# The exponentials of an attention block, turned by DMA in fp16 halves instead of by TensorE in fp32

## The chip, the core and the metric

The kernel runs on one core of a Trainium2 chip. The core has five engines that run their own instruction lists and meet only at semaphores: TensorE (PE, matrix products and 128x128 transposes, writes PSUM), VectorE (DVE), ScalarE (ACT), GpSimd (POOL, which here works on SBUF alone) and SyncE (SP, which issues the DMAs). The metric is the device time of one execution in microseconds.

## What is computed

```
x  = x + layernorm(attention(layernorm(x)))          # 16 batches of 512 rows, 128 wide
x  = x + layernorm(ffn(layernorm(x)))

attention(x): scores = (x*w_lhs) @ (x*w_rhs).T       # 512 x 512 per batch
              softmax(scores, axis=2) @ x
ffn(x):       h = silu(x @ W1.T * s1) * (x @ W2.T * s2)   # 512 hidden
              h = gelu(h @ H1.T * sh1); h = gelu(h @ H2.T * sh2)
              h @ W3.T * s3
```

## The kernel before

All data are fp32, and precision is kept by splitting each operand of a product into a rounded part ("hi") and the rest ("lo"), so that a product is hi·hi + hi·lo + lo·hi. For the exponentials the two parts are fp16, as for the normalized rows `xn` with which they are multiplied; everywhere else they are fp32r.

Sixteen batches go through a software pipeline in steps. In step i the batch i+1 is normalized and turned (`prep`), batch i has its scores, softmax and attention product (`att`), batch i-1 gets its residual sum and is turned for the FFN (`mid`), batch i-2 is in the FFN's layers (`ffn`), and batch i-3 has its last layer and its output (`tail`). `start` holds the batches 0 and 1 ahead of the loop, `finish` the last two FFNs; 14 steps lie between. The order of the work on each engine is written out by hand in each engine's `step`, `start` and `finish`.

The part that the change touches is the way of the exponentials, for each batch in four blocks j of 128 rows. `scores` (PE) fills one of two score banks; `row_max` (DVE) takes the row extreme; `softmax` (ACT) writes `exps[:, j, :]`, 128x512 fp32 in SBUF; `turn_e` (PE, through `turn`, L282) transposes it in four pieces into the PSUM bank `eT_bank`; `high_e` (ACT, L610) rounds that bank to fp16 as `eT_hi`; `low_e` (DVE, L777) takes the difference as `eT_lo`; `attend` (PE, L277) multiplies the turned halves with `xn` into `mix_bank`. `eT_bank` is one bank, so a turn waits until the difference of the block before has been taken; the FFN's last layer writes into the same bank under the name `w3_bank`.

In the FFN `gated` (DVE, L805) multiplies the two halves of the first layer into `h_full`; `high_A` (DVE, L813) rounds it to `hA_hi` and `low_A` (DVE) takes the difference.

GpSimd works through a list of short dependent operations: for each of the four layer norms, `rstd` (four operations on 128x4, one of them a power, L1083), then `normalize_x`, `normalize_x1`, `shift_x1` or `shift_x` in four pieces of 128x128; and `high_xn`, one 128x512 cast. In a step the list runs: `high_xn(a)`; `rstd` and `normalize_x` of `prep`; `rstd` and `shift_x1` of `tail`; `rstd` and `normalize_x1` of `mid`; `scaled_eps`, `rstd` and `shift_x` of `att`. On PE, `turn_x(prep)` waits for `xn` and `turn_x2(mid)` for `x2n`; PE's list is in order, so all that stands behind such a turn waits too. SP's list is in order as well; it issues four loads and stores of 256 KB and the output in a step.

## Time and profile before

| | before |
|---|---|
| time, median of 3 runs | 543.9 us (542.62 to 545.62) |
| span of the profiled execution | 548.2 us |
| one step in the steady part (profile) | 31.67 us |
| PE, DVE, ACT, POOL busy in such a step | 29.60, 26.47, 23.96, 17.89 us |
| PE idle in it | 2.06 us: 1.80 ahead of `turn_x2`, 0.26 ahead of `turn_x` |

The profile is of one further execution, whose span (first to last instruction) is given; the table of runs gives the time of the others. In the profile's rows a line number names the instruction's place in the kernel, "idle" is the engine's idle time just before the instruction and the arrow names what ended it. PE's matmuls overlap one another, so their cost is better read from one start to the next than from their durations.

### The profile page before, as it was taken

What the parts mean: (1) busy time and instruction counts of PE and PEld (TensorE: products, weight loads), DVE (VectorE), ACT (ScalarE), POOL (GpSimd) and SP (SyncE); (2) the same over time, 40 slices, a digit from 0 to 9 for tenths busy, and PEclk for the clock granted to TensorE, in tenths of its full rate; (3) what the DMA queues carried; (4) which work ended last, traced back from release to release, by engine and by line L of the source; (5) the groups of instructions that cost most, each with busy time, mean ns of one, the idle gap of its engine ahead of it and who ended that gap; (6) DMA issues with size and microseconds to landing.
All of it is one profiled execution on the core that took longest, in us unless ns stands there. A gap on an engine that the chain in (4) does not pass through costs nothing.

```text
span 548.2 us, 10143 instructions
## 1 busy us (share of the span) xinstructions
PE 485.0 (88%) x2818; PEld 386.8 (71%) x2818; DVE 430.9 (79%) x1160; ACT 393.2 (72%) x657; POOL 283.5 (52%) x568
## 2 busy tenths in 40 slices
PE   0765999999899989989898998989899998999992
PEld 0544777777777768777786877777777776877781
DVE  2873969889797978879697987969698797878762
ACT  3673777878697777868686786878678686875861
POOL 5364143837555472755547384655638365255332
PEclk9977999999999999999999999999999999999997
DMA  7010010100302020020202011020201102020111
GB/s 269 19 50 13 20 59 1 62 37 0 97 0 96 0 96 0 18 77 0 96 0 96 0 40 56 0 96 0 96 0 57 38 0 77 1 77 2 38 39 38
DMA packets 12549, 24.13 MB, mean 44 GB/s; under 512 B 1520, under 2 KB 1520, under 8 KB 12528
## 3 DMA queue, kind: packets, MB, share of 16 engines
q1 hardware_dynamic: 12528, 23.87, 12.6%
q8 instruction: 11, 0.18, 0.1%
q14 instruction: 10, 0.08, 0.0%
HBM read 11.28 MB, written 4.19 MB: 28 GB/s over the span
## 4 chain that ended last, share of the span: by engine, by line
PE 42%; POOL 30%; issue 14%; DVE 9%; ACT 2%; POOLq 2%; DMA 0%; DVEq 0%; SPq 0%
PE hid_bank L353 13%; PE hid_bank L277 10%; POOL x2n L1100 6%; PE score_bank L277 5%; POOL ln_x_rstd L1083 5%; PE mix_bank L277 5%; PE eT_bank L375 5%; POOL xn L1100 4%; POOL w_raw L1095 3%; POOL ln_y_rstd L1083 3%; POOL ln_x_shift L1088 2%; PE score_bank L282 2%; DVE hA_lo L777 2%; POOL ln_y_var_eps L1079 2%; POOL ln_x_scaled_mean L1085 2%
## 5 line engine op out<-in xcount | busy, mean ns | idle before, releaser
L628 ACT ACTIVATE w_raw<-hid_bank,columns 128x512 f32<-128x512 f32 x128 | 88.7, 693 | 25.6 <-PE hid_bank L353 21.0
L353 PE MATMUL hid_bank<-hA_hi,w_hi 128*128 128x512 f32 x256 | 104.6, 409 | 0.4 <-DVE w_raw L805 0.4
L353 PE MATMUL hid_bank<-hB_hi,w_hi 128*128 128x512 f32 x256 | 104.7, 409 | 0.0
L353 PE MATMUL hid_bank<-hA_lo,w_hi 128*128 128x512 f32 x256 | 101.0, 395 | 0.0
L353 PE MATMUL hid_bank<-hB_lo,w_hi 128*128 128x512 f32 x256 | 100.9, 394 | 0.0
L618 ACT ACTIVATE w_raw<-hid_bank,columns 128x512 f32<-128x512 f32 x64 | 43.6, 684 | 40.2 <-PE hid_bank L277 40.2
L777 DVE TENSOR_TENSOR hC_lo<-w_raw,hC_hi 128x512 fp32r<-128x512 f32 x64 | 45.7, 716 | 22.7 <-ACT hC_hi L629 22.6
L610 ACT CAST eT_hi<-eT_bank 128x512 f16<-128x512 f32 x64 | 37.9, 593 | 33.1 <-PE eT_bank L282 32.6
L1079 POOL TENSOR_SCALAR ln_x_var_eps<-ln_x_mean_var 128x4 f32<-128x4 f32 x32 | 9.5, 297 | 99.3 <-DVE ln_x_mean_var L790 98.0
L277 PE MATMUL hid_bank<-x2T_hi,w_hi 128*128 128x512 f32 x128 | 54.5, 426 | 3.7 <-issue 3.2
L805 DVE SCALAR_TENSOR_TENSOR w_raw<-hid_bank,columns,w_raw 128x512 f32<-128x512 f32 x64 | 47.7, 745 | 11.8 <-ACT w_raw L618 11.8
L353 PEld LDWEIGHTS hid_bank<-hA_hi,w_hi 128*128 128x128 f32 x256 | 48.2, 188 | 12.0 <-DVE w_raw L805 1.2
L353 PEld LDWEIGHTS hid_bank<-hB_hi,w_hi 128*128 128x128 f32 x256 | 48.2, 188 | 9.6
L353 PEld LDWEIGHTS hid_bank<-hB_lo,w_hi 128*128 128x128 f32 x256 | 48.3, 189 | 9.3
L777 DVE TENSOR_TENSOR hB_lo<-w_raw,hB_hi 128x512 fp32r<-128x512 f32 x64 | 45.7, 713 | 11.5 <-ACT hB_hi L629 11.5
L353 PEld LDWEIGHTS hid_bank<-hA_lo,w_hi 128*128 128x128 f32 x256 | 48.3, 189 | 8.8
L604 ACT ACTIVATE exps<-score_bank,neg_max 128x512 f32<-128x512 f32 x64 | 43.9, 687 | 13.7 <-DVE neg_max L795 10.9
L277 PE MATMUL hid_bank<-x2T_lo,w_hi 128*128 128x512 f32 x128 | 51.2, 400 | 2.5 <-issue 2.5
L777 DVE TENSOR_TENSOR eT_lo<-eT_bank,eT_hi 128x512 f16<-128x512 f32 x64 | 43.6, 681 | 4.4 <-ACT eT_hi L610 4.3
L282 PE MATMUL eT_bank<-ident,exps 128*128 128x128 f32 x256 | 40.1, 280 | 7.3 <-ACT exps L604 3.9
L277 PE MATMUL mix_bank<-xn_hi,eT_hi 128*128 128x128 f16 x256 | 46.3, 222 | 0.2 <-DVE eT_lo L777 0.2
L277 PE MATMUL mix_bank<-xn_hi,eT_lo 128*128 128x128 f16 x256 | 45.9, 220 | 0.0
(85 smaller groups left out, 1229.3 us busy)
## 6 DMA issues: line engine op xcount, KB each, us to landing
x_in<-x_dram SPq DMA_DIRECT2D x16, 256.0 KB, 2.8
x_res<-x_dram SPq DMA_DIRECT2D x16, 256.0 KB, 2.7
x_all<-x SPq DMA_DIRECT2D x16, 256.0 KB, 2.3
x_tail<-x_all SPq DMA_DIRECT2D x16, 256.0 KB, 2.8
out_dram<-w_raw SPq DMA_DIRECT2D x16, 256.0 KB, 2.0
w_raw<-weights_dram SPq DMA_DIRECT2D x5, 512.0 KB, 5.9
w_raw<-weights_dram SPq DMA_DIRECT2D x1, 256.0 KB, 7.3
columns<-columns_dram SPq DMA_DIRECT2D x1, 9.5 KB, 2.4
```

The lines of the kernel that those rows point to most:

```text
L277: mm = nc.tensor.matmul(out, lhs, rhs, start=(n == 0), stop=(n == len(pairs) - 1))
L282: mm = nc.tensor.transpose(bank[:, t * P:(t + 1) * P], src[:, t * P:(t + 1) * P], ident[:, :])
L353: mm = nc.tensor.matmul(hid_bank[m][:, :], lhs, rhs, start=(k == 0 and n == 0), stop=(k == K - 1 and n == len(pairs) - 1))
L375: mm = nc.tensor.matmul(w3_bank[:, :], lhs, rhs, start=(k == 0 and n == 0), stop=(k == K - 1 and n == len(pairs) - 1))
L604: nc.scalar.activation(exps[:, j, :], score_bank[j % 2][:, :], ACT.Exp, bias=neg_max[:, j:j + 1], scale=-1.0, accum_out=row_sum[:, j:j + 1 ...
L610: nc.scalar.copy(eT_hi[:, j, :, :].rearrange("p t s -> p (t s)"), eT_bank[:, :]).then_inc(eT_hi_ready, 1)
L618: nc.scalar.activation(gate[:, m % 2, :], hid_bank[2 * (m % 2)][:, :], ACT.Silu, scale=columns[:, S1 + m:S1 + m + 1]).then_inc(gate_ready, 1)
L628: nc.scalar.activation(h_full[:, m, :], hid_bank[m][:, :], ACT.Gelu, scale=scale)
L777: return nc.vector.tensor_tensor(out, a, b, ALU.subtract)
L805: nc.vector.scalar_tensor_tensor(h_full[:, m, :], hid_bank[2 * (m % 2) + 1][:, :], columns[:, S2 + m:S2 + m + 1], gate[:, m % 2, :], ALU.m ...
L1083: nc.gpsimd.tensor_tensor(norm.rstd[:, :], norm.var_eps[:, :], minus_half[:, :], ALU.pow).then_inc(norm.chain, 1)
L1100: op = nc.gpsimd.tensor_scalar(out[:, t, :], src[:, t, :], norm.rstd[:, t:t + 1], norm.shift[:, t:t + 1], ALU.mult, ALU.add)
```

## The change

- `turn_e` moves from PE to SP: the block's two fp16 halves, side by side in a new SBUF tile `e_split` (128 rows, 2x512), are turned by one DMA transpose into `eT` (128x8x128).
- `high_e` moves from ACT to POOL: it casts `exps[:, j, :]` (SBUF) to fp16, where it rounded the turned bank (PSUM) before. `low_e` stays on DVE and now reads two SBUF tiles.
- `high_A` moves from DVE to ACT.
- `eT_bank` goes; the bank is `w3_bank` alone, and two waits for it go.
- The lists of all engines are written anew around these moves. On SP `store(g)` goes to the end of a step, behind the four transposes, and `load_x_res` ahead of them. In `start` the order of PE is changed so that `scores(1, 0)` and `scores(1, 1)` come ahead of `attend(0, 0)`, and `attend(1, 0)` and `attend(1, 1)` come behind `turn_x2(0)`.

```diff
--- before.py
+++ after.py
-        eT_hi = sb("eT_hi", [P, T, T, P], f16)
-        eT_lo = sb("eT_lo", [P, T, T, P], f16)
+        e_split = sb("e_split", [P, T, 2, S], f16)
+        eT = sb("eT", [P, T, 2, T, P], f16)
...
+            def turn_e(a, j):
+                sp.wait_ge(e_lo_ready, a * T + j + 1)
+                apart(sp)
+                wait_free(sp, pv_done, T, a, j + 1 - T)
+                apart(sp)
+                sp.dma_start_transpose(eT[:, j, :, :, :].rearrange("p h t s -> p (h t) s"),
+                                       e_split[:, j, :, :].rearrange("p h s -> p (h s)")).then_inc(eT_landed[j], 16)
...
-            def turn_e(b, j):
-                pe.wait_ge(exp_done, b * T + j + 1)
-                if j == 0:
-                    wait_free(pe, yT_ready, 1, b, -2)
-                wait_free(pe, eT_lo_ready, T, b, j)
-                turn(eT_bank, exps[:, j, :], eT_turned)
...
             def attend(b, j):
...
-                pe.wait_ge(eT_lo_ready, b * T + j + 1)
+                pe.wait_ge(eT_landed[j], b * 16 + 16)
...
             def softmax(b, j):
                 act.wait_ge(max_ready, b * T + j + 1)
-                wait_free(act, eT_turned, T, b, j + 1 - T)
+                wait_free(act, e_lo_ready, T, b, j + 1 - T)
...
-            def high_e(b, j):
-                act.wait_ge(eT_turned, b * T + j + 1)
-                wait_free(act, pv_done, T, b, j + 1 - T)
-                nc.scalar.copy(eT_hi[:, j, :, :].rearrange("p t s -> p (t s)"), eT_bank[:, :]).then_inc(eT_hi_ready, 1)
+            def high_A(b, m):
...
+                nc.scalar.copy(hA_hi[:, m, :], h_full[:, m, :]).then_inc(hA_hi_ready, 1)
...
             def low_e(b, j):
-                dve.wait_ge(eT_hi_ready, b * T + j + 1)
-                minus(eT_lo[:, j, :, :].rearrange("p t s -> p (t s)"), eT_bank[:, :],
-                      eT_hi[:, j, :, :].rearrange("p t s -> p (t s)")).then_inc(eT_lo_ready, 1)
+                dve.wait_ge(e_hi_ready, b * T + j + 1)
+                minus(e_split[:, j, 1, :], exps[:, j, :], e_split[:, j, 0, :]).then_inc(e_lo_ready, 1)
...
+            def high_e(b, j):
+                pool.wait_ge(exp_done, b * T + j + 1)
+                apart(pool)
+                wait_free(pool, eT_landed[j], 16, b, 0)
+                apart(pool)
+                nc.gpsimd.tensor_copy(e_split[:, j, 0, :], exps[:, j, :]).then_inc(e_hi_ready, 1)
```

GpSimd's list in a step (here the second, which the loop's steps repeat), from `high_xn` to the first piece of `normalize_x`; `ln_x_rstd` and the like are the small tiles of `rstd`. Before:

```order
L1114 CAST xn_hi<-xn 128x512 [waits xn_ready,pv_done]
L1079 TENSOR_SCALAR ln_x_var_eps<-ln_x_mean_var 128x4 [waits ln_x_mean_var_done]
L1083 TENSOR_TENSOR ln_x_rstd<-ln_x_var_eps,minus_half 128x4 [waits ln_x_chain]
L1085 TENSOR_TENSOR ln_x_scaled_mean<-ln_x_mean_var,ln_x_rstd 128x4 [waits ln_x_chain]
L1088 TENSOR_SCALAR ln_x_shift<-ln_x_scaled_mean 128x4 [waits ln_x_chain]
L1100 TENSOR_SCALAR xn<-x_in,ln_x_rstd,ln_x_shift 128x128 [waits ln_x_chain,xT_turned,xn_lo_ready]
```

After:

```order
L1092 CAST xn_hi<-xn 128x512 [waits xn_ready,pv_done]
L1099 CAST e_split<-exps 128x512 [waits exp_done,eT_landed0]
L1099 CAST e_split<-exps 128x512 [waits exp_done,eT_landed1]
L1099 CAST e_split<-exps 128x512 [waits exp_done,eT_landed2]
L1057 TENSOR_SCALAR ln_x_var_eps<-ln_x_mean_var 128x4 [waits ln_x_mean_var_done]
L1061 TENSOR_TENSOR ln_x_rstd<-ln_x_var_eps,minus_half 128x4 [waits ln_x_chain]
L1063 TENSOR_TENSOR ln_x_scaled_mean<-ln_x_mean_var,ln_x_rstd 128x4 [waits ln_x_chain]
L1066 TENSOR_SCALAR ln_x_shift<-ln_x_scaled_mean 128x4 [waits ln_x_chain]
L1099 CAST e_split<-exps 128x512 [waits ln_x_chain,exp_done,eT_landed3]
L1078 TENSOR_SCALAR xn<-x_in,ln_x_rstd,ln_x_shift 128x128 [waits xT_turned,xn_lo_ready]
```

Three casts to `e_split` stand ahead of `rstd(prep)` and the fourth between it and `normalize_x(prep)`.

SP's list in the same step. Before:

```order
L213 DMA x_in<-x_dram 128x512 [waits xn_ready]
L226 DMA x_tail<-x_all 128x512 [waits x1_saved]
L230 DMA out_dram<-w_raw 128x512 [waits y_ready]
L221 DMA x_all<-x 128x512 [waits x1_ready]
L217 DMA x_res<-x_dram 128x512 [waits att_base_ready]
```

After:

```order
L213 DMA x_in<-x_dram 128x512 [waits xn_ready]
L226 DMA x_tail<-x_all 128x512 [waits x1_saved]
L217 DMA x_res<-x_dram 128x512 [waits att_base_ready]
L237 DMA_TRANSPOSE eT<-e_split 128x8x128 [waits e_lo_ready,pv_done]
L221 DMA x_all<-x 128x512 [waits x1_ready]
L237 DMA_TRANSPOSE eT<-e_split 128x8x128 [waits e_lo_ready,pv_done] x3
L230 DMA out_dram<-w_raw 128x512 [waits y_ready]
```

The transposes wait for `e_lo_ready` from DVE, and the store for `y_ready` now stands behind the last of them.

ScalarE's list in the same step, from the first `silu` to the last exponential (`w_raw<-hid_bank` is `silu`, L642 or L643 is `scale_y`). Before:

```order
L618 ACTIVATE w_raw<-hid_bank,columns 128x512 [waits gated_done,gated_mm] x4
L604 ACT_TABLE_LOAD [waits rs_chain,eT_turned]
L604 ACTIVATE exps,row_sum<-score_bank,neg_max 128x512 [waits max_ready]
L604 ACTIVATE exps,row_sum<-score_bank,neg_max 128x512 [waits eT_turned,max_ready]
L642 ACTIVATE w_raw<-eT_bank,columns 128x512 [waits w3_mm]
L604 ACTIVATE exps,row_sum<-score_bank,neg_max 128x512 [waits eT_turned,max_ready]
L610 CAST eT_hi<-eT_bank 128x512 [waits pv_done,eT_turned]
L604 ACTIVATE exps,row_sum<-score_bank,neg_max 128x512 [waits eT_turned,max_ready]
```

After:

```order
L619 ACTIVATE w_raw<-hid_bank,columns 128x512 [waits gated_done,gated_mm] x2
L611 CAST hA_hi<-w_raw 128x512 [waits gated_done,h1_mm]
L619 ACTIVATE w_raw<-hid_bank,columns 128x512 [waits gated_done,gated_mm]
L611 CAST hA_hi<-w_raw 128x512 [waits gated_done]
L619 ACTIVATE w_raw<-hid_bank,columns 128x512 [waits gated_done,gated_mm]
L611 CAST hA_hi<-w_raw 128x512 [waits gated_done]
L604 ACT_TABLE_LOAD [waits rs_chain,e_lo_ready]
L604 ACTIVATE exps,row_sum<-score_bank,neg_max 128x512 [waits max_ready]
L611 CAST hA_hi<-w_raw 128x512 [waits gated_done]
L604 ACTIVATE exps,row_sum<-score_bank,neg_max 128x512 [waits e_lo_ready,max_ready]
L643 ACTIVATE w_raw<-w_bank,columns 128x512 [waits w3_mm]
L604 ACTIVATE exps,row_sum<-score_bank,neg_max 128x512 [waits e_lo_ready,max_ready] x2
```

Four roundings of the gated product have come in, three of them ahead of the first exponential, and the rounding of the turned bank between the third and fourth exponential has gone.

## Rows read from the trace of the kernel before

**Rows 1.** The page: span, and the chain that ended last by engine.
```profile
span 548.2 us, 10143 instructions
...
PE 42%; POOL 30%; issue 14%; DVE 9%; ACT 2%; POOLq 2%; DMA 0%; DVEq 0%; SPq 0%
```
**Rows 2.** Waits of engines over the span: us in total, times, longest.
```profile
PE score_bank L282 <- POOL x2n L1100: 20.5, 13, 1.8
```
**Rows 3.** One step in two stretches: length, then busy us (instructions) by engine.
```profile
235.81:251.38 15.57, 15.57 (x98) 12.73 (x99) 12.69 (x35) 11.21 (x19) 4.18 (x10) 1.00 0.05 19
251.38:267.48 16.10, 14.04 (x81) 11.07 (x79) 13.78 (x39) 12.75 (x22) 13.71 (x25) 1.00 0.19 65
```
**Rows 4.** Timeline of POOL in that step: start, us, instruction, idle before.
```profile
245.11 0.61 POOL L1114 CAST xn_hi<-xn 128x512 f16<-128x512 f32 x1
251.38 0.43 POOL L1079 TENSOR_SCALAR ln_x_var_eps<-ln_x_mean_var 128x4 f32<-128x4 f32 x1 [5.66 <-DVE ln_x_mean_var L790]
251.89 1.02 POOL L1083 TENSOR_TENSOR ln_x_rstd<-ln_x_var_eps,minus_half 128x4 f32<-128x4 f32 x1
...
254.18 2.62 POOL L1100 TENSOR_SCALAR xn<-x_in,ln_x_rstd,ln_x_shift 128x128 f32<-128x128 f32 x4 [0.34 <-POOL ln_x_shift L1088]
256.88 0.74 POOL L1079 TENSOR_SCALAR ln_y_var_eps<-ln_y_mean_var 128x4 f32<-128x4 f32 x1
...
261.79 0.19 POOL L1079 TENSOR_SCALAR ln_x_var_eps<-ln_x_mean_var 128x4 f32<-128x4 f32 x1
...
264.60 2.63 POOL L1100 TENSOR_SCALAR x2n<-x,ln_x_rstd,ln_x_shift 128x128 f32<-128x128 f32 x4 [0.31 <-POOL ln_x_shift L1088]
```
**Rows 5.** Timeline of DVE in that step.
```profile
243.52 0.42 DVE L813 CAST hA_hi<-w_raw 128x512 fp32r<-128x512 f32 x1
...
245.12 0.89 DVE L813 CAST hA_hi<-w_raw 128x512 fp32r<-128x512 f32 x1
...
250.81 0.37 DVE L790 BATCH_NORM_AGGREGATE ln_x_mean_var<-ln_x_stats 128x2 f32<-128x6 f32 x4
...
256.88 0.69 DVE L777 TENSOR_TENSOR hB_lo<-w_raw,hB_hi 128x512 fp32r<-128x512 f32 x1 [0.40 <-ACT hB_hi L629]
```
**Rows 6.** Timeline of ACT in that step.
```profile
244.49 0.69 ACT L618 ACTIVATE w_raw<-hid_bank,columns 128x512 f32<-128x512 f32 x1 [0.70 <-PE hid_bank L277]
245.37 1.28 ACT L604 ACT_TABLE_LOAD   x1 [0.20 <-DVE neg_max L795]
...
248.65 0.68 ACT L642 ACTIVATE w_raw<-eT_bank,columns 128x512 f32<-128x512 f32 x1
249.47 0.69 ACT L604 ACTIVATE exps<-score_bank,neg_max 128x512 f32<-128x512 f32 x1
```
**Rows 7.** Timeline of PE in that step.
```profile
235.81 0.63 PE L282 MATMUL score_bank<-ident,x2n 128*128 128x128 f32 x4 [1.80 <-POOL x2n L1100]
...
249.63 0.60 PE L282 MATMUL eT_bank<-ident,exps 128*128 128x128 f32 x4
249.99 0.48 PE L353 MATMUL hid_bank<-hA_hi,w_hi 128*128 128x512 f32 x1
...
267.48 0.63 PE L282 MATMUL score_bank<-ident,x2n 128*128 128x128 f32 x4 [1.80 <-POOL x2n L1100]
...
269.82 0.22 PE L277 MATMUL mix_bank<-xn_hi,eT_hi 128*128 128x128 f16 x1
```
**Rows 8.** Groups by form: count, busy us, mean ns, idle before.
```profile
L610 ACT CAST eT_hi<-eT_bank 128x512 f16<-128x512 f32 x64 | 37.9, 593 | 33.1 <-PE eT_bank L282 32.6
```
**Rows 9.** DMA issues by tile: count, KB each, us to landing.
```profile
x_all<-x SPq DMA_DIRECT2D x16, 256.0 KB, 2.3
```
**Rows 10.** Timeline of POOL in `start`.
```profile
21.10 1.74 POOL L1100 TENSOR_SCALAR xn<-x_in,ln_x_rstd,ln_x_shift 128x128 f32<-128x128 f32 x4 [0.33 <-POOL ln_x_shift L1088]
```
**Rows 11.** Timeline of DVE in `start`.
```profile
28.82 0.89 DVE L782 BATCH_NORM_STATS2 ln_att_stats<-mix_bank 128x6 f32<-128x128 f32 x4
```
**Rows 12.** Timeline of PE in `start`.
```profile
43.67 0.60 PE L282 MATMUL score_bank<-ident,x2n 128*128 128x128 f32 x4
```

185 lines of the change are left out of this document (90 added, 95 removed).

## The prediction, made before the changed kernel ran

> **What bounds the kernel now.** I read the chain that ended last first [rows 1]: 42% of the span on PE and 30% on POOL, so two engines share the bound, although POOL is busy for little more than half of the time. The waits say where they meet [rows 2]: PE stood still for 20.5 us, in 13 places, until `x2n` was normalized. The timeline then gives one step, from one `turn_x2` to the next, 235.81 to 267.48, 31.67 us [rows 7]; the 14 steps from `start` to `finish` are much alike. It has two halves [rows 3]. In the first, 15.57 us, PE is never idle: it goes from `turn_x2` through the rest of the attention product, the gated layer and the scores, behind which DVE takes the last extremes and statistics. In the second, 16.10 us, POOL is busy for 13.71 us, from the first operation of `rstd(prep)` at 251.38 to the last piece of `x2n` [rows 4], and the gaps are only those of dependent small operations. It had been idle for 5.66 us before. PE is ahead of it there: it waits 1.80 us at `turn_x2` [rows 7]. So the period is the sum of a PE part and a POOL part. PE time taken from the second part is worth nothing, POOL time added to it is paid in full.
>
> **What the change takes off PE.** A turn of the exponentials takes 0.36 us from its start to the next start, 249.63 to 249.99 [rows 7], four in a step 1.4 us. All four stand in the second part or at the seam: the first comes only behind the last scores, the others behind it. What they free turns into a longer wait at `turn_x` and `turn_x2`. Value: 0 us a step. That is the main thing that the change pays for, and it is off the path.
>
> **ScalarE.** It loses four roundings of the turned bank, 593 ns each [rows 8], and gains four of the gated product, which I take as equal. Three now stand ahead of the first exponential. ACT finishes the last `silu` at 245.18 and starts the exponential's table load at 245.37 [rows 6]; the first two roundings fit in its idle time between the `silu`s (0.70 us ahead of the last one [rows 6]), the third pushes the exponentials back by some 0.5 us and the fourth again by 0.5. Against that stood idle time ahead of the second and third exponential, since the third begins 4.1 us after the table load does [rows 6], of which the load (1.28 us), two exponentials of 0.69 and `scale_y` of 0.68 fill 3.3 [rows 6]. I expect the third to end near 250.3, where it ends now. DVE loses four casts of 0.42 us [rows 5] in the first half, where PE bounds. Value of both: 0, with +0.5 us a step as the bad end.
>
> **GpSimd.** Here the change adds to the bound. Four casts of 128x512 fp32 to fp16 join its list; the same cast of `xn` takes 0.61 us [rows 4]. The first three stand ahead of `rstd(prep)`, in the 5.66 us of idle time. The third needs the third exponential, ends near 251.1, and `rstd` starts at 251.38 today: just hidden. The fourth stands between `rstd(prep)` and `normalize_x(prep)`, inside the busy part: 0.61 us plus some 0.15 us for its own waits (half of the 0.34 us that such waits leave ahead of `xn` [rows 4]), which is 0.75 us on the path. Behind it queue `xn`, the output's shift and `x2n`, and for these PE waits. The ends for the casts are 0 (the fourth falls into a gap) and 3.1 us (all four behind the statistics, if the exponentials come late). I take 0.75 because the order of the list says it.
>
> **The two engines' common port.** The trace shows that a POOL operation and a DVE operation with two SBUF inputs hold each other up. At 256.88 both start; DVE's `hB_lo` runs 0.69 us, and POOL's addition on 128x4 takes 0.74 us [rows 4, 5] where the same addition takes 0.19 at 261.79 [rows 4]. `xn`, four pieces, takes 2.62 us [rows 4] against 1.74 us for the same in `start` [rows 10]. And the cast `hA_hi` takes 0.89 us beside the cast of `xn` at 245.12, 0.42 otherwise [rows 4, 5]. `low_e` reads a PSUM bank today and two SBUF tiles after, so four more operations of the kind fall into POOL's busy part. Such an operation costs POOL some 0.44 us when it hits (`xn`: 0.88 us more beside two of them). Ends: 0 and 4 x 0.44 = 1.8 us a step. I take 0.6 us, since the 1.02 us powers [rows 4] show no such stretching and fill part of the time, and the rest overlaps waits that exist already. The Trainium skill ("SBUF — State Buffer", "SBUF: two separate sides") says that the pair of ports common to both engines is locked for a whole instruction and that the loser waits in full. By that rule the sum would be at the upper end where each of the four meets a long POOL operation; the trace agrees with it in the 0.74 us.
>
> **The transposes.** No row shows one. The nearest is the SBUF to SBUF copy of 256 KB, the same amount: 2.3 us from issue to landing [rows 9]. Four a step, in one queue. The first low part can be ready at about 251.8, behind the statistics of 250.81 [rows 5], and the fourth attention product starts at 269.82 [rows 7], or 271.2 with the step longer. That leaves 19 us; less one landing of 2.3 us, four transposes fit if one takes up to about 4.2 us in the queue. SP's other work of the step, the store behind the last transpose among it, has its data late and its reader a step later, so it is covered to the same point. At the price of the copy the whole turn is hidden: value 0. I take that, and it is the least certain step. The Trainium skill ("Advanced Engine Details and Errata", "X-Bar Transpose (TRN2)") calls transposing DMAs as fast as ordinary ones, which would leave the sum as it is; no run here shows it yet.
>
> **Start and finish.** In `start` nothing covers the chain. Batch 0: four casts behind `normalize_x(1)`, 2.4 us less the ACT and PE trips that go, then a transpose's landing of 2.3 us; the statistics of the product, now at 28.82 [rows 11], come some 2 us later. Batch 1: four casts stand in POOL's chain ahead of `x2n`, 3 us, and `turn_x2(0)`, now at 43.67 [rows 12], moves to about 49; behind it four products wait for the last transposes, some 2 us. Together 7 us, with 3 and 12 as ends (transposes at 1 and 3.5 us). In `finish` two FFNs have `high_A` on another engine than its neighbours: +1 us.
>
> **The sum.** Per step 0.75 + 0.6 = 1.35 us; it counts in 13 steps, the places where PE waits for `x2n` [rows 2]: 17.5 us. With 7 and 1 it is 25.5 us on the profile's 548.2, so 573.7. The profile's span stands 4.3 us above the median of the runs shown, 543.9, so I give 569.4.
>
> **Rivals.**
> *Slow transposes.* If one takes more than 4.2 us in the queue, the products wait, and the whole of the turn becomes part of the ring: each further microsecond costs 4 us a step, 52 over 13 steps, and 8 in `start`. At 5 us that is 569 + 42 + 15, about 626; at 6 us some 690. Against it speaks the copy's 2.3 us; for it, that writes of turned data are in small pieces. The Trainium skill ("VectorE: DVE Perf Modes", "The three transpose paths") gives 1309 ns for one 128x128 piece by DMA; eight such pieces in line would be 10.5 us by estimate, and with it the time would be above 900 us.
> *Even.* The fourth cast and the port cost nothing and `start` 3 us: 543.9 + 3, about 547.
> *Faster.* POOL's part gets shorter instead: with four casts fewer, DVE reaches the statistics of `prep` earlier, POOL starts before 251.38, and the 1.4 us that leave PE count in full. Per step -1.4, over 13 steps -18, with 7 in `start`: about 533. It decides if the third cast ends before 250; the third exponential starts at 249.47 [rows 6] and speaks against it.
> *All casts on the path.* If ACT's roundings delay the exponentials by 1 us or more, two to four casts lie in the busy part: 1 to 2.3 us more a step, 582 to 599. I count it in with the forecast's own range, 550 to 599.
>
> **How the numbers follow.** Forecast with its range 0.63, slow transposes 0.17, even 0.08, faster 0.12. The range of 8 in 10 runs from 549 to 626: below it lie the faster and even cases, nearly 0.2 together less what ends just above; above it lies the larger half of the slow transposes. Some slow transposes end inside, so about 0.2 is left out or slightly more. Faster by over 0.5% 0.12, within 0.5% (about what a measurement of this kernel can tell from no change) 0.08, slower 0.80.
>
> **What would show it.** In the changed profile: PE's waits for `xn` and `x2n`, of which the latter is 1.80 us a step now [rows 7], grow to 4 or 5 us together; POOL goes from `rstd(prep)` to the last piece of `x2n` in 17 to 18 us instead of 16; the step lasts about 33.0 us; the third `e_split` cast ends close to 251 in the step's time; the DMA issues show a transpose landing within 2 to 4 us; and PE never waits for a transpose in the steady steps. If it waits there, slow transposes have it. If the step is 31.7 us or less and PE's waits have not grown, the POOL argument is wrong.

## The result, and the profile after

The changed kernel takes 597.5 us (median of 4 runs, 596.8 to 599.4), the kernel before beside it 544.7 us. The ratio is 1.097, with a 95% interval of 1.091 to 1.103. The forecast, 569.4 us, had the direction; the loss of 53 us is twice the 25.5 it had summed up.

The page of the changed kernel, to be read beside [rows 1]. PE now carries 63% of the chain that ended last, POOL 13%, and the granted clock of PE is 0.89 over the span (0.98 before).

```profile
span 597.6 us, 9882 instructions
...
PE 63%; DVE 15%; POOL 13%; issue 6%; ACT 2%; DMA 0%; POOLq 0%; DVEq 0%; SPq 0%; ACTq 0%
```

PE's waits (us in total, times, longest). The wait for `x2n` of [rows 2] is gone from the steps; in its place PE waits for `xn`, in every step.

```profile
PE score_bank L304 <- POOL xn L1078: 60.9, 16, 11.6
PE score_bank L304 <- POOL x2n L1078: 12.5, 2, 10.0
```

One step, from `turn_x2` to `turn_x2`, is 267.57 to 301.69, 34.12 us against 31.67 before [rows 3]. PE's timeline around `turn_x`, and the step in stretches (length, busy us with instructions of PE, PEld, DVE, ACT, POOL, then the granted clock, DMA share, GB/s):

```profile
288.00 0.40 PE L368 MATMUL hid_bank<-hB_lo,w_hi 128*128 128x512 f32 x1
291.37 1.11 PE L304 MATMUL score_bank<-ident,xn 128*128 128x128 f32 x4 [2.98 <-POOL xn L1078]
...
293.14 0.63 PE L368 MATMUL hid_bank<-hB_hi,w_hi 128*128 128x512 f32 x1
293.56 0.63 PE L368 MATMUL hid_bank<-hB_lo,w_hi 128*128 128x512 f32 x1
...
297.52 0.39 PE L368 MATMUL hid_bank<-hB_lo,w_hi 128*128 128x512 f32 x1
297.75 0.39 PE L368 MATMUL hid_bank<-hB_hi,w_hi 128*128 128x512 f32 x1
```
```profile
292.20:296.90 4.70, 4.70 (x13) 3.71 (x12) 2.48 (x6) 1.18 (x2) 3.78 (x9) 0.50 0.00 0
297.30:301.60 4.30, 4.30 (x28) 3.41 (x27) 0.72 (x2) 2.59 (x5) 2.32 (x7) 1.00 0.51 183
267.57:291.37 23.80, 20.42 (x119) 15.84 (x117) 21.24 (x61) 19.91 (x34) 12.52 (x22) 0.98 0.28 62
291.37:301.69 10.32, 10.32 (x44) 8.32 (x45) 3.68 (x9) 3.86 (x7) 7.05 (x18) 0.72 0.26 85
```

The clock granted to PE is 0.50, the 1.2 GHz level, for the 4.7 us behind the wait: a product of 128x512 starts every 0.43 us instead of every 0.23. From `turn_x` on PE is never idle, and `x2n`, ready at 299.58, waits 2.1 us for it.

POOL's list in the same step, to be read beside [rows 4]:

```profile
282.75 1.03 POOL L1099 CAST e_split<-exps 128x512 f16<-128x512 f32 x1 [1.17 <-ACT exps L604]
283.87 0.20 POOL L1057 TENSOR_SCALAR ln_x_var_eps<-ln_x_mean_var 128x4 f32<-128x4 f32 x1
...
285.25 0.96 POOL L1063 TENSOR_TENSOR ln_x_scaled_mean<-ln_x_mean_var,ln_x_rstd 128x4 f32<-128x4 f32 x1
...
287.03 0.98 POOL L1099 CAST e_split<-exps 128x512 f16<-128x512 f32 x1 [0.42 <-POOL ln_x_shift L1066]
288.01 3.21 POOL L1078 TENSOR_SCALAR xn<-x_in,ln_x_rstd,ln_x_shift 128x128 f32<-128x128 f32 x4
291.31 0.51 POOL L1057 TENSOR_SCALAR ln_y_var_eps<-ln_y_mean_var 128x4 f32<-128x4 f32 x1
...
297.82 1.76 POOL L1078 TENSOR_SCALAR x2n<-x,ln_x_rstd,ln_x_shift 128x128 f32<-128x128 f32 x4 [0.31 <-POOL ln_x_shift L1066]
```

The third exponential begins 0.48 us later in the step (14.14 us behind `turn_x2` against 13.66 [rows 6, 7]). It does not wait for ScalarE's roundings but for VectorE's extreme, ahead of which two more low parts `hA_lo` now stand in VectorE's list (ACT's row, then DVE's):

```profile
281.71 0.69 ACT L604 ACTIVATE exps<-score_bank,neg_max 128x512 f32<-128x512 f32 x1 [0.42 <-DVE neg_max L794]
```
```profile
280.21 0.80 DVE L776 TENSOR_TENSOR hA_lo<-w_raw,hA_hi 128x512 fp32r<-128x512 f32 x1
280.93 0.68 DVE L794 TENSOR_REDUCE neg_max<-score_bank 128x1 f32<-128x512 f32 x1
```

`rstd(prep)` starts 16.30 us behind `turn_x2` instead of 15.57, and from there to the end of `xn` it is 7.35 us instead of 5.42. What follows is shorter than before: from the end of `xn` to the end of `x2n` 8.36 us instead of 10.43, because POOL's small operations and `x2n` (1.76 us, not 2.63) no longer meet VectorE's.

The transposes, with the copy of [rows 9] for comparison (count, KB each, us to landing):

```profile
x_all<-x SPq DMA_DIRECT2D x16, 256.0 KB, 2.6
...
eT<-e_split SPq DMA_TRANSPOSE x64, 3.1
```

They occupy SP for 1.25 us each, and PE never waits for one in the steady steps.

**Where the time went.** The two profiled spans differ by 49.4 us (548.2, 597.6). Up to the second `turn_x2` (79.3 and 96.8), `start` and the first step, it is 17.5 us; in the twelve steps from there to the fourteenth (378.2 and 409.6) 31.5 us; in the rest 0.4 us.

The trace of the kernel before is of an execution that took longer than its runs. In every other kernel here the run that was profiled took 1.7 to 1.9 us more than its span, which makes 550 us for this one by estimate, where the runs lie between 541 and 551 and the medians beside the other kernels between 543 and 547. Of its twelve steps two last 30.7 us and ten 31.7. So what follows from its steps may be off by some 5 us over the twelve, and differences against it come out that much too small for a slower kernel and too large for a faster one.

### The profile page after: what moved, and what is told of

It reads as the page before. It is cut to its first block, busy times and chain, and to the rows that moved or that the text cites. A ratio compares the mean times of both kernels' runs of the same rounds, so it can differ in the third digit from the quotient of the medians.

```text
span 597.6 us, 9882 instructions
## 1 busy us (share of the span) xinstructions
PE 496.1 (83%) x2562; PEld 388.3 (65%) x2562; DVE 409.0 (68%) x1096; ACT 390.8 (65%) x657; POOL 315.5 (53%) x632
## 4 chain that ended last, share of the span: by engine, by line
PE 63%; DVE 15%; POOL 13%; issue 6%; ACT 2%; DMA 0%; POOLq 0%; DVEq 0%; SPq 0%; ACTq 0%
PE hid_bank L368 30%; PE hid_bank L299 10%; POOL xn L1078 8%; PE mix_bank L299 7%; PE score_bank L299 7%; DVE e_split L776 5%; PE w_bank L389 4%; PE score_bank L304 4%; DVE x L841 2%; DVE ln_y_stats L781 2%; DVE xn_lo L776 1%; POOL ln_x_rstd L1061 1%; DVE ln_x_mean_var L789 1%; POOL x2n L1078 1%; DVE ln_y_mean_var L789 1%
## 5 line engine op out<-in xcount | busy, mean ns | idle before, releaser
L368 PE MATMUL hid_bank<-hB_hi,w_hi 128*128 128x512 f32 x256 | 123.5, 482 | 5.2 <-DVE hB_lo L776 5.0
L368 PE MATMUL hid_bank<-hB_lo,w_hi 128*128 128x512 f32 x256 | 117.5, 459 | 0.0
L1099 POOL CAST e_split<-exps 128x512 f16<-128x512 f32 x64 | 49.6, 779 | 71.5 <-ACT exps L604 65.8
L368 PEld LDWEIGHTS hid_bank<-hB_hi,w_hi 128*128 128x128 f32 x256 | 60.6, 237 | 24.3 <-ACT hB_hi L630 10.4
L304 PE MATMUL score_bank<-ident,xn 128*128 128x128 f32 x64 | 17.3, 424 | 60.9 <-POOL xn L1078 60.9
L368 PEld LDWEIGHTS hid_bank<-hB_lo,w_hi 128*128 128x128 f32 x256 | 59.4, 232 | 12.9
L1059 POOL TENSOR_TENSOR ln_att_var_eps<-ln_att_mean_var,rs_eps 128x4 f32<-128x4 f32 x16 | 3.5, 216 | 103.4 <-DVE ln_att_mean_var L789 103.4
L368 PEld LDWEIGHTS hid_bank<-hA_lo,w_hi 128*128 128x128 f32 x256 | 48.2, 188 | 10.5
L304 PEld LDWEIGHTS score_bank<-ident,xn 128*128 128x128 f32 x64 | 11.1, 212 | 67.4 <-issue 49.1
L776 DVE TENSOR_TENSOR e_split<-exps,e_split 128x512 f16<-128x512 f32 x64 | 45.1, 711 | 12.4 <-POOL e_split L1099 12.4
L299 PE MATMUL mix_bank<-xn_hi,eT 128*128 128x128 f16 x512 | 53.5, 227 | 0.0
```

Source lines behind the costliest of these rows:

```text
L299: mm = nc.tensor.matmul(out, lhs, rhs, start=(n == 0), stop=(n == len(pairs) - 1))
L304: mm = nc.tensor.transpose(bank[:, t * P:(t + 1) * P], src[:, t * P:(t + 1) * P], ident[:, :])
L368: mm = nc.tensor.matmul(hid_bank[m][:, :], lhs, rhs, start=(k == 0 and n == 0), stop=(k == K - 1 and n == len(pairs) - 1))
L776: return nc.vector.tensor_tensor(out, a, b, ALU.subtract)
L1099: nc.gpsimd.tensor_copy(e_split[:, j, 0, :], exps[:, j, :]).then_inc(e_hi_ready, 1)
```

## The experiments

Most are judged by four stretches of the step, read from the timelines of PE and POOL and given as the median of ten steps: A, from `turn_x2` to the first operation of `rstd(prep)`; B, from there to the end of `xn`; C, from there to the end of `x2n`; D, from there to the next `turn_x2`. D is 0.24 us where PE is waiting for `x2n`, more where PE is late. The last columns are the second `turn_x2`, the twelve steps behind it, and the median with its ratio to the kernel before, which ran beside each.

| kernel | A | B | C | D | step | 2nd | 12 steps | us | ratio |
|---|---|---|---|---|---|---|---|---|---|
| before | 15.57 | 5.42 | 10.43 | 0.24 | 31.67 | 79.3 | 378.2 | 544.7 | |
| after | 16.30 | 7.35 | 8.36 | 2.12 | 34.13 | 96.8 | 409.6 | 597.5 | 1.097 |
| e1_filler | 16.31 | 7.36 | 9.08 | 0.25 | 33.02 | 95.2 | 396.1 | 584.2 | 1.067 |
| e7_before_casts | 15.84 | 6.61 | 9.03 | 0.24 | 31.72 | 84.4 | 380.5 | 556.8 | 1.022 |
| e12_sbuf_low_only | 15.57 | 6.66 | 9.61 | 0.26 | 32.11 | 82.2 | 385.0 | 561.9 | 1.025 |
| e10_before_sbuf_low | 15.81 | 7.63 | 9.34 | 0.94 | 33.71 | 86.3 | 402.7 | 584.2 | 1.075 |
| e11_sbuf_low_filler | 15.85 | 7.65 | 9.63 | 0.24 | 33.39 | 83.0 | 400.1 | 577.6 | 1.054 |
| e9_highA_dve | 17.38 | 7.35 | 8.88 | 0.50 | 34.11 | 96.5 | 409.2 | 599.3 | 1.104 |
| b2_before_agg | 14.04 | 4.66 | 11.25 | 0.24 | 30.19 | 78.8 | 362.7 | 535.8 | 0.980 |
| c3_act_agg | 14.44 | 4.85 | 11.04 | 0.05 | 30.38 | 86.7 | 364.6 | 543.4 | 0.994 |

**The theories.** First: besides what the forecast held, a late `xn` leaves PE idle and its clock falls behind that. Rivals: POOL's chain alone sets the step; the transposes disturb; ScalarE's later exponentials do it.

### Products that fill PE's wait

```
+ keep_warm(st.prep, 13)      # 13 products 128x512 into xT_bank
  turn_x(st.prep)
```

> The changed kernel with 13 products more on PE ahead of each turn_x of the steps (128x512, of weights that are there anyway, into the bank that turn_x then overwrites; the output is not touched). They fill the wait of 2.98 us for xn, which the trace of the changed kernel shows at 291.37, with products of 0.233 us. Theory (the clock): the products behind that wait run at the lower level (0.427 us from one to the next instead of 0.233, for some 12 of them), which costs about 2.5 us of the 34.12 us step; xn is awaited as before, but behind it the granted clock stays at 1.00, PE reaches turn_x2 2.5 us earlier and there waits some 0.4 us for x2n. Step 32.0 us, in all about 597.5 - 12 x 2.1 = 572 us (569 to 576). Rival (POOL alone): the step is set by the time at which POOL is done with xn and x2n, whatever clock PE has; then work added to PE brings nothing, 597 us or a little more.

The clock stays up and 13.3 us come back: 584.2 us, ratio 1.067 (1.061 to 1.074). Two stretches of this kernel, behind `turn_x` and up to it, columns as above:

```profile
317.00:326.30 9.30, 7.87 (x46) 6.30 (x45) 4.92 (x10) 4.87 (x8) 7.72 (x17) 1.00 0.28 87
326.30:350.00 23.70, 23.30 (x129) 18.28 (x129) 20.26 (x60) 19.02 (x32) 13.00 (x23) 1.00 0.29 65
```

From `turn_x` to `turn_x2` it is 9.30 us instead of 10.32, of which PE works 7.87, so the low clock cost PE 2.4 us there. Only 1.1 us a step is gained: with the clock up PE waits 1.4 us for `x2n` again. The rival "POOL alone" holds for the rest: this step is 1.35 us longer than before, and A, B and C explain all of it (0.74 + 1.94 - 1.35 = 1.33).

### The fourth cast behind xn; the casts on ScalarE, without and with filling products

```
  rstd(ln_x, st.prep)
- high_e(a, 3)
  normalize_x(st.prep)
+ high_e(a, 3)
```

> The changed kernel with the fourth cast of the exponentials behind normalize_x(prep) instead of ahead of it on GpSimd, in the steps alone. Theory (clock, provoked by a late xn): xn ends earlier by the cast and its waits, some 1.0 us, PE's wait of 2.98 us falls to some 2.0; the step gets shorter by 1.0 us, and by up to 2.5 us if the clock's fall goes with it: 12 x 1.0 = 12 us at least, about 585 us, as low as 570. Rival (the transposes bound the step): the fourth transpose leaves 3.5 us later and the last product waits for it; 600 us or more. Rival (the fourth cast is hidden): 597 us, no change.

594.3 us, ratio 1.087: 3 us less, not 12. PE's wait at `turn_x` falls to 1.34 us, but now it waits up to 3.29 us at `turn_x2`, and steps between 33.1 and 34.8 us mix. The rows of this kernel:

```profile
363.17 0.63 PE L304 MATMUL score_bank<-ident,x2n 128*128 128x128 f32 x4 [3.27 <-POOL x2n L1078]
386.83 0.65 PE L304 MATMUL score_bank<-ident,xn 128*128 128x128 f32 x4 [1.34 <-POOL xn L1078]
419.86 0.65 PE L304 MATMUL score_bank<-ident,xn 128*128 128x128 f32 x4 [1.34 <-POOL xn L1078]
```
```profile
363.20:368.00 4.80, 4.80 (x43) 4.27 (x44) 0.71 (x2) 2.53 (x4) 0.19 (x1) 0.64 0.00 0
386.80:391.00 4.20, 4.17 (x14) 3.35 (x15) 3.58 (x13) 1.17 (x2) 3.35 (x6) 0.59 0.40 76
397.70:402.00 4.30, 4.30 (x48) 3.79 (x49) 2.07 (x7) 3.05 (x4) 0.50 (x2) 1.00 0.01 4
419.90:424.00 4.10, 4.10 (x20) 3.42 (x21) 3.56 (x13) 1.18 (x2) 3.25 (x6) 1.00 0.39 74
```

The fall of the clock moved to the other wait, and behind two equal waits of 1.34 us it fell once and once not. So the theory stands in kind, but the length of one wait does not say whether the clock falls.

```
+ high_e(a, 0)   # ScalarE, behind softmax(a, 1); 1, 2 and 3 likewise
```

> The changed kernel with the casts of the exponentials on ScalarE in the steps (start is left as it is): one behind the exponential it reads, the others each behind the next one, the fourth ahead of the last gelu. GpSimd then has the list of the kernel before. Theory (casts on GpSimd plus the port it shares with VectorE push xn back, and PE's clock falls behind that wait): xn is ready 1.5 to 2 us earlier, the wait at turn_x gets under 1.5 us and the clock stays near 1.00; step 31.5 to 32.5 us, in all 565 to 577 us. ScalarE's 4 casts of 0.6 us may push the gelus back: up to 585. Rival (the transposes or ScalarE's roundings of the gated product are what costs): within 5 us of 597.

588.3 us, from 583.5 to 597.8, too uneven for a ratio; its steps lie between 32.0 and 34.4 us.

```
+ keep_warm(xT_bank, ..., 6)   # ahead of turn_x
+ keep_warm(x2T_bank, ..., 8)  # ahead of turn_x2
```

> The kernel with the casts of the exponentials on ScalarE (the one whose steps alternate between 32.0 and 34.5 us, and whose waits at turn_x2 alternate between 0.85 and 2.7 us) with products added on PE that fill its waits: 6 of 128x512 ahead of turn_x and 8 ahead of turn_x2, into the banks that are overwritten anyway. Theory (the alternation is PE's clock, lowered behind the longer of the waits): with the waits filled all steps last alike, 32.0 to 32.5 us, the granted clock is 1.00 in the steps: 588.3 or, by its profiled run, 581.9 less 6 x 2.2 = 567 to 575 us. Rival (the alternation has another cause, such as a transfer that is late every other time): it stays, 582 us or more, and the fillers add to it.

579.1 us, ratio 1.063, all steps between 32.6 and 32.7 us at a clock of 1.00. So the clock made the steps uneven. The total is 4 us and the step 0.1 us above the expected ranges, which the fillers themselves may be: PE is not idle ahead of `turn_x` at all.

### Every transpose twice

```
+ sp.dma_start_transpose(eT_twin, e_split[:, j]).then_inc(twin_landed, 16)
  sp.dma_start_transpose(eT[:, j], e_split[:, j]).then_inc(eT_landed[j], 16)
```

> The changed kernel with each of the 64 transposes issued twice, the first time to a spare tile that nobody reads; the second waits for nothing more than before, and the twin only for the twin before it. This doubles the bytes and the packets of the transposes and SP's time on them (1.25 us each). Theory (the transposes are hidden, PE never waits for one in the steps of the changed kernel): in the steps nothing, in start 2 batches whose last transposes come 1.3 to 5 us later: 598 to 607 us. Rival (contention: the transposes' small packets slow other transfers or the engines' access to SBUF, and this is a part of the 53 us): 4 more a step bring as much again as the first 4, over 610 us.

604.6 us, ratio 1.106. The steps are 34.12 us as before, the second `turn_x2` comes at 103.6 instead of 96.8. Its waits of PE show transposes awaited three times, none in the steady steps:

```profile
PE mix_bank L305 <- DMA eT<-e_split: 5.7, 3, 2.4
```

So the transposes cost nothing in the steps, and time in `start`, where four more a batch cost 6.8 us.

### Back from the other end: the kernel before with one part of the change

Four casts more on POOL, with nothing else:

```
+ spare_cast(a, 0); spare_cast(a, 1); spare_cast(a, 2)
  rstd(ln_x, st.prep)
+ spare_cast(a, 3)
  normalize_x(st.prep)
```

> The kernel before with four casts of 128x512 fp32 to fp16 more a batch on GpSimd, at the places of the changed kernel's (three ahead of rstd(prep), one behind it; in start four and two and two), each waiting for its exponential, writing to a spare tile; VectorE and ScalarE do what they did. Nothing is turned by DMA. Theory (GpSimd's list is the steady cost, and a wait at turn_x of over 2 us brings PE's clock down behind it): without the four low parts that read two SBUF tiles the cast costs some 0.75 to 1.1 us of POOL's chain, the step lasts 32.4 to 32.8 us, the wait at turn_x grows from 0.26 to 1 to 1.5 us and the clock stays up: 12 x 0.75 to 1.1 on 546.5 and some 3 to 6 in start, 559 to 566 us. Rival (the turns' place on PE, DMA or SBUF traffic carry the cost, not GpSimd): under 552 us. Rival (clock falls here too): the step is over 33.5 us and the whole over 575.

556.8 us, ratio 1.022 (1.014 to 1.029). The total is under the expectation, and its place is another: 5.1 us up to the second `turn_x2`, while the step grows by 0.05 us. B is 1.19 us longer, C 1.40 shorter. (By the medians the casts cost 10.7 us in all, by the spans 7.2: the step's 0.05 may be some 0.3 too small.) Then the low parts, which read a piece of the weights, so that the low half of the exponentials is left out of the product:

```
- minus(eT_lo, eT_bank, eT_hi)
+ minus(eT_lo, w_hi[:, 0:S].bitcast(f32), eT_hi)
```

> The kernel before with the four added casts on GpSimd, and in addition its four low parts of the turned exponentials a batch read their first operand from SBUF (a piece of the weights) in place of the PSUM bank; they still stand where they stood. The product of the low half is therefore not that of the reference. Theory (a two-input operation on SBUF stretches GpSimd's beside it): against the same kernel without that edit (556.8 us, steps of 31.73 us) POOL's chain from rstd(prep) to x2n gets longer by 0.5 to 1.2 us, and the step too, since the wait at turn_x2 there is only 0.38 us: 32.2 to 32.9 us, in all 562 to 571 us. Rival (the low parts cost POOL nothing where they stand, and the 1.2 us that the changed kernel loses come from ScalarE's later exponentials): within 2 us of 556.8.

584.2 us, ratio 1.075 (1.070 to 1.080), 13 us beyond the upper end. No transpose by DMA and no rounding on ScalarE is in it, and three quarters of the change's ratio is there. POOL's rows of the same place, of the kernel with casts alone and then of this one:

```profile
260.17 0.46 POOL L1087 TENSOR_TENSOR ln_x_scaled_mean<-ln_x_mean_var,ln_x_rstd 128x4 f32<-128x4 f32 x1
...
261.44 0.61 POOL L1123 CAST spare<-w_hi 128x512 f16<-128x512 f32 x1 [0.42 <-POOL ln_x_shift L1090]
```
```profile
271.29 1.06 POOL L1087 TENSOR_TENSOR ln_x_scaled_mean<-ln_x_mean_var,ln_x_rstd 128x4 f32<-128x4 f32 x1
...
273.17 0.98 POOL L1123 CAST spare<-w_hi 128x512 f16<-128x512 f32 x1 [0.42 <-POOL ln_x_shift L1090]
```

Both stretch beside a VectorE operation that reads two SBUF tiles, by 0.60 and 0.37 us. PE's wait at `turn_x` grows from 1.72 to 2.73 us and the clock falls in most steps. The same with PE's waits filled, and without the casts:

> The kernel before with the four added casts and with low parts that read SBUF (the one of 584.2 us, whose low half of the product is not the reference's), and ahead of each turn_x of the steps 13 products more of 128x512 on PE, as in the first experiment. Theory (the 27 us between the kernels with PSUM and with SBUF low parts are some 1.0 us a step of the port and some 1 us of PE's clock, which falls behind a wait of 2.74 us but not behind one of 1.72): the clock stays up, the step falls from 33.7 to 32.6 to 33.0 us, 584.2 less 12 x 0.7 to 1.1: 571 to 576 us. Rival (the port alone makes the difference, the clock is a bystander): 582 us or more.

577.6 us, ratio 1.054: the total is between the theory's 576 and the rival's 582, and 3.3 us of the gain come ahead of the second `turn_x2`. The clock is 1.00 in the steps, but the step is still 33.39 us, above the theory's 32.6 to 33.0. The clock is worth 0.3 us a step here, not 1; for the steps the rival, VectorE's reading from SBUF without the clock, was nearer.

> The kernel before with the low parts reading SBUF (so that the low half of the product is not the reference's) and without the added casts. Theory (the wait at turn_x decides: the port makes POOL's chain to xn some 0.5 to 1.0 us longer, which leaves the wait at 1.0 to 1.6 us and the clock up): 31.8 to 32.6 us a step, 543.4 and some 12 x 0.2 to 0.9, 546 to 555 us; the casts and the port together cost more than their sum. Rival (additive: the port's 27 us come with or without the casts): 565 to 572 us.

561.9 us, ratio 1.025 (1.020 to 1.030), above the 555 of the theory and below the rival's 565. Over the twelve steps the casts alone cost 2.3 us, the low parts alone 6.8, both together with the clock up 21.9. B adds up nearly (1.19 and 1.24, together 2.23), but C, which falls by 1.40 and by 0.82, together falls by 0.80 only. So of a later `xn` all is made up behind it in the first kernel, two thirds in the second and a third in the third. How much is made up does not follow from the delay alone; which operations meet behind `xn` was not taken apart.

### ScalarE's roundings undone

```
- high_A on ScalarE behind silu
+ high_A on VectorE behind gated
```

> The changed kernel with the rounding of the gated product back on VectorE, in the kernel before's places, in the steps and in finish. Theory (the four roundings on ScalarE delay the third exponential by some 0.5 us, 14.14 us behind turn_x2 against 13.66, and with it the third cast and rstd(prep) by up to 0.73 us): rstd(prep) starts 0.3 to 0.7 us earlier in the step, PE's wait at turn_x is under 2.7 us, the step 33.4 to 33.9 us, in all 588 to 594 us, and more if the clock stays up with it. Rival (VectorE's four casts of 0.42 us take the place: its extremes come as much later): 596 to 600 us.

599.3 us, ratio 1.104: the rival holds. A even grows to 17.38 us; the third exponential then waits 1.96 us for VectorE's extreme. The roundings' place is a part of A, and this undoing only moves it; what they cost on ScalarE is therefore not shown by it. Its step is 34.11 us like that of the changed kernel, though A, C and D differ; so are those of three other kernels here (34.10 to 34.13 us). Why such different lists settle at one step isn't explained by these stretches, and stays open. In the kernel `s1_start` below, whose steps have the lists of the changed kernel, they begin at 32.87 us and reach 34.1 only in the seventh, with nearly the same A, B and wait at `turn_x`; what grows is D, from 0.06 to 2.14 us.

### Start

```
  GpSimd:  rstd(ln_x1, 0); normalize_x1(0)   # now ahead of high_e(1, 0..3)
  VectorE: add_attention(0) and its statistics ahead of low_e(1, 0)
```

> The changed kernel with another order in start alone: on GpSimd the statistics and the normalizing of x1 of batch 0 stand ahead of the four casts of batch 1, on VectorE add_attention(0) and its statistics ahead of the low parts of (1, 0) and (1, 1). Theory (what start costs beyond the forecast's 7 us is order: add_attention(0) at 47.71 stands behind two low parts which wait for casts that stand behind the normalizing of batch 2): turn_x2(0) moves from 56.7 to about 50 us, the transposes of batch 1 end about where they end now, so that 2 to 6 us of it are kept: 591 to 595.5 us. Rival (start is bound by the transposes' landing and PE's low clock alone): turn_x2(0) is earlier, but turn_x2 of the next step stays at 96.8, 597.5 us. The steps stay at 34.12 us in either case.

598.3 us, ratio 1.099: no gain in the median. `turn_x2(0)` moves to 48.9, and 1.3 of these 7.8 us are left at the next one. Its waits of 2.87 and 2.97 us at `turn_x`, with the stretches behind them, tell again that the wait's length doesn't decide on the clock:

```profile
119.31 0.55 PE L304 MATMUL score_bank<-ident,xn 128*128 128x128 f32 x3 [2.87 <-POOL xn L1078]
218.19 0.69 PE L304 MATMUL score_bank<-ident,xn 128*128 128x128 f32 x2 [2.97 <-POOL xn L1078]
```
```profile
119.30:128.40 9.10, 7.86 (x44) 6.26 (x45) 4.72 (x10) 4.86 (x8) 7.63 (x17) 1.00 0.31 92
218.20:228.30 10.10, 10.10 (x45) 8.12 (x45) 3.69 (x9) 3.87 (x7) 7.00 (x18) 0.74 0.29 86
```

```
- high_e(0, 0..3), high_e(1, 0..3) on GpSimd
+ the same on ScalarE, each behind its exponential or the next
```

> The changed kernel with the eight casts of the exponentials in start on ScalarE, each behind its exponential or the one after; the steps are left as they are. Theory (start is late because GpSimd's casts of batch 1 stand behind the normalizing of batch 2 and around the statistics of x1, and hold VectorE's two-input operations up at 23.5): the low parts of batch 0 take 0.6 us each instead of 2.2 for the first, the transposes of batch 1 are issued some 6 to 8 us earlier, turn_x2(0) comes at 48 to 51 instead of 56.7, and turn_x2 of the next step at 87 to 91 instead of 96.8: 588 to 592 us in all. Rival (start is bound by the transposes and PE's low clock, as the other order of start suggests, which kept 1.3 of 7.8 us): turn_x2 of the next step at 94 or more, over 594 us.

591.2 us, ratio 1.089 (1.084 to 1.094). The second `turn_x2` comes at 87.7 instead of 96.8, so 9.1 us of the 17.5 go with the casts' move off GpSimd. VectorE's four low parts of batch 0, in the changed kernel and here:

```profile
23.49 3.99 DVE L776 TENSOR_TENSOR e_split<-exps,e_split 128x512 f16<-128x512 f32 x4 [1.53 <-POOL e_split L1099]
```
```profile
21.65 1.54 DVE L791 TENSOR_TENSOR e_split<-exps,e_split 128x512 f16<-128x512 f32 x2
23.66 1.29 DVE L791 TENSOR_TENSOR e_split<-exps,e_split 128x512 f16<-128x512 f32 x2 [0.47 <-ACT e_split L612]
```

### Statistics of prep earlier

In the kernel before and in the changed one, `x_statistics` and `aggregate` of `prep` among the gated products, and `rstd(prep)` ahead of the casts:

> The kernel before, in the steps with the statistics of prep on VectorE behind the first gated product, the aggregation behind the second, and the low part of xn ahead of the second extreme; GpSimd's list is unchanged, so that rstd(prep) and xn can start behind the cast of xn (246.0 in the step of the trace) instead of at 251.38. Nothing of the change is in it. Theory (the period is a PE part and a POOL part in a ring through the statistics of prep): POOL does 5.4 us of its 13.7 in its idle time of 5.66 us, PE never waits for x2n, the step falls from 31.67 to about 29.5 to 30.5 us, 546.5 less 12 x 1.2 to 2.2: 520 to 532 us. Rival (PE alone is the bound with all its work of 29.8 us and DVE's order suffers): 535 to 546 us.

545.8 us, ratio 1.001 (0.998 to 1.004): the rival. The step falls by 0.5 us only; PE now waits for VectorE's gated product, 3.6 us in 12 places.

> The changed kernel with, in the steps, the statistics of prep on VectorE behind the first gated product, the aggregation behind the second, and on GpSimd rstd(prep) and normalize_x(prep) ahead of the four casts. Theory (the change's steady cost lies in xn's place behind casts that wait for exponentials, and in PE's clock behind the wait for xn; PE's own work is 29.6 us less 1.4 us of turns): the wait for xn is gone, the granted clock is 1.00 in the steps, the step lasts 29.5 to 31.0 us, 597.5 less 12 x 3.1 to 4.6: 542 to 560 us. The start still costs its 17 us. Rival (VectorE's list gets longer ahead of the gated products, or GpSimd's four casts push the output and x2n, so that x2n becomes the bound with steps over 32.5 us): 575 us or more.

576.1 us, ratio 1.060: mostly the rival, though it is not the casts alone. The wait for `xn` is gone from the steps, PE waits 2.26 us for `x2n` instead, and the steps lie between 30.9 and 34.7 us. With the casts on ScalarE in addition, and then with 8 products ahead of `turn_x2`:

> A candidate: the changed kernel with all casts of the exponentials on ScalarE, in start and in the steps, and with the statistics of prep early on VectorE, so that GpSimd normalizes prep in its idle time before the scores end. Theory (with the casts off GpSimd and xn early nothing waits for xn; PE's work is 30.6 us as in the kernel before with early statistics, less 1.4 us of turns): steps of 29.5 to 30.8 us, start 8 us longer than before: 530 to 548 us. If PE's wait at turn_x2 gets over 2 us and the clock falls behind it, 550 to 565.

> The candidate before this one with 8 products of 128x512 more ahead of each turn_x2 of the steps, which fill PE's wait there. Theory (the clock falls behind waits of over 2 us): if the candidate shows such waits, this one is faster by 0.5 to 1 us a step and its clock is 1.00; if it doesn't, it is slower by at most what the products take beyond the wait, up to 1.9 us a step. 530 to 560 us.

560.9 us (1.028) and 554.2 us (1.014): the waits of 2.4 us at `turn_x2` did bring the clock down in some steps, and the fillers gave 7.5 us over the twelve steps back.

### The ring, and the change without its costs

```
  row_max(a, 2)
+ aggregate(ln_x, st.prep)   # it stood behind row_max(a, 3)
  ...
  row_max(a, 3)
+ low_xn(a)                  # it stood behind add_attention(b)
  ...
  y_statistics(g)
+ aggregate(ln_y, g)         # it stood behind low_B(f, 0)
```

> A candidate: the kernel before, in the steps with VectorE's aggregation of the statistics of prep ahead of the last two parts of the gated product and of the last extreme instead of behind them, the low part of xn right behind the last extreme, and the aggregation of the output's statistics right behind them. Nothing of the change is in it. Theory (a ring of a PE part and a POOL part closed through VectorE's aggregation): rstd(prep) starts 1.5 to 2 us earlier in the step than 15.57, xn too, the output's chain starts 0.5 to 1 us earlier, and PE's waits of 2.06 us a step shrink by as much: steps of 30.5 to 31.2 us, 6 to 14 us less in all, 531 to 541 us where the kernel before takes 545. Rival (the early statistics of the other variant made PE wait for VectorE's gated products in place of x2n; here the same comes with the last extreme): 543 to 547 us, no change.

535.8 us, ratio 0.980 (0.978 to 0.983): 10.6 us faster than the kernel before, from the move of three operations on VectorE, and the fastest kernel here. A is 1.53 us shorter, B 0.76 shorter, C 0.82 longer, and the step 1.48 shorter (by the traces; the spans differ by 16.1 us and the medians by 10.6, so it may be some 0.5 less). This is the forecast's ring, closed through VectorE's aggregation. PE's waits and its last step here:

```profile
PE score_bank L282 <- POOL x2n L1098: 7.0, 14, 0.7
```
```profile
290.24:320.40 30.16, 29.73 (x176) 23.64 (x177) 26.22 (x73) 23.95 (x41) 17.12 (x35) 1.00 0.12 43
```

> The changed kernel with all casts of the exponentials on ScalarE, with VectorE's order as in the candidate beside it (the aggregation of prep ahead of the last extreme, that of the output right behind its statistics), and with 5 products more ahead of turn_x2 that keep PE busy. Theory (with the casts off GpSimd and the clock up the change's turns by DMA are worth what they take off PE only if PE is the bound): steps of 30.5 to 31.5 us, start 6 to 8 us longer than before, 545 to 555 us: no faster than the kernel before, and slower than that candidate by the start. Rival (with the turns off PE it is the faster one): under 540 us.

543.4 us, ratio 0.994 (0.992 to 0.996), 54 us less than the changed kernel, a little under the expected 545 to 555 and under the kernel before, and slower than its neighbour (0.980). The steps are 30.38 us against 30.19: the turns by DMA gain nothing in the steps here, where the filling products stand in the place of PE's wait for POOL, and the second `turn_x2` is 7.9 us later. The step of this kernel:

```profile
269.04:299.42 30.38, 29.61 (x166) 22.87 (x166) 24.88 (x69) 25.60 (x44) 17.60 (x36) 1.00 0.30 76
```

PE has 29.61 us of work in it, filling products among it, so it says nothing of what the change could reach without them.

## Why the forecast was right in direction and short by half

**What bounds the kernel: right.** An earlier aggregation, which takes 1.53 us from A with nothing taken off PE or POOL, shortens the step by 1.48 by the traces, or some 0.5 less by the medians.

**Turns off PE, 0 us: right.** They only let PE arrive earlier and wait longer.

**ScalarE and VectorE, 0 with +0.5 as the bad end: the bad end came, by another way.** The third exponential is 0.48 us later, and the third cast lasts 1.03 us beside a low part, not 0.61. By the rows, "just hidden" was wrong by these two: A grew by 0.73 us. The forecast looked for the delay in ScalarE's roundings; the row has the exponential wait for VectorE's extreme, which the new order of VectorE's list puts behind two low parts. No experiment put that order alone back, so the share of each stays read, not shown.

**The fourth cast and the port, 0.75 + 0.6 us a step: the sum right by luck, its parts not.** With the clock kept up the step is 1.35 us longer, the very figure, as +0.74 (A), +1.94 (B) and -1.35 (C). The forecast missed that C would shrink when `xn` is later: it took each added microsecond as paid in full, and the casts alone cost 0.05 by the traces. The forecast also had the powers free of stretching, from rows of 1.02 us; in another step of the same trace one takes 1.33:

```profile
163.07 1.33 POOL L1083 TENSOR_TENSOR ln_y_rstd<-ln_y_var_eps,minus_half 128x4 f32<-128x4 f32 x1
```

It missed as well that the two don't add. The Trainium skill ("SBUF — State Buffer", "SBUF: two separate sides") has the loser wait for the whole of the other's instruction. The stretched rows agree in kind: the 0.37 and 0.60 us of the experiments are below VectorE's 0.68, as they would be where the other had begun before, and the 0.96 us of the addition at 285.25, 0.20 where it is alone, ends with the second of two such operations of VectorE in a row.

**PE's clock: the step that failed; it stood in the sum at nothing, without a reason.** The forecast let PE's waits grow to 4 or 5 us and priced PE's time behind them as before. Behind the wait for `xn` (2.98 us) PE ran at 1.2 GHz for 4.7 us. That made PE late for `x2n` and the step 1.1 us longer: 409.6 less 396.1, 13.5 us. In the step of before the waits of 1.80 us left the clock at 1.00 [rows 3, 7], but a stretch in `start` of that trace shows the price, and the forecast did not use it:

```profile
48.00:56.00 8.00, 4.23 (x10) 3.05 (x11) 0.99 (x2) 0.90 (x2) 3.60 (x9) 0.57 0.01 2
```

A bad end from it, products at half speed for some microseconds of each step, would have been due as soon as the forecast let the waits grow.

**Start, 7 us with 12 as the end: mis-sized, 17.5 up to the second `turn_x2`.** The first step is in it: at the first `turn_x2` (43.67 and 56.70) it is 13.0, and 1.3 of the rest are the clock in that step (from there to the second it is 38.85 us in `e1_filler`, 40.14 in the changed kernel). Of the 17.5, 9.1 go when the casts leave GpSimd for ScalarE; for them the forecast had 2.4 and 3, less the trips that it took off. What remains is not taken apart further; that the transposes stand in its path is shown by the doubled ones, which cost 6.8 us more. PE's clock in `start` is low too, behind waits of 8.43 and 10.01 us; what it costs there wasn't tried.

**Finish, +1 us: 0.4.**

**The transposes, hidden up to 4.2 us each: right.** 3.1 us to landing, 1.25 us of SP. The Trainium skill ("Advanced Engine Details and Errata", "X-Bar Transpose (TRN2)") calls them as fast as ordinary DMAs; the copy of the same bytes takes 2.6 us here, so that is nearly so. From its figure for one piece ("VectorE: DVE Perf Modes", "The three transpose paths") the forecast had estimated 10.5 us for eight in line; that estimate doesn't hold for one instruction of eight pieces, the figure itself was not measured here. In the same rival 15 us of `start` at 5 us a transpose are too many by its own price: 0.8 us at 8 us each are 6.4. Nothing of the result hangs on it.

In numbers: 17.9 us of POOL's chain in twelve steps (396.1 less 378.2; forecast 17.5 in thirteen), 13.5 of the clock (0), 17.5 in `start` (7), 0.4 behind (1): 49.3 of the 49.4 us between the two spans. The medians differ by 3.4 us more, which no stretch accounts for. The 597.5 us lie inside the forecast's own 550 to 599, but by luck: its upper end stood for two to four casts behind late exponentials, and what filled the range was the clock and `start`. Of the signs that the forecast listed, the transposes' 2 to 4 us and PE's not waiting for them came true. The step was to last 33.0 us (34.12, and 33.02 with the clock up), PE's waits to grow to 4 or 5 us (2.98), and `rstd(prep)` to `x2n` 17 to 18 us (15.7, since C shrank).
